# First-layer chunks of a DLRM cross-interaction kernel: every chunk in three rounded passes

**Trace summary.** The page is one execution under the profiler, slowest core; times in us unless marked ns, Lnnn a source line. Parts: engine busy times, 40 slices in busy tenths (PEclk is TensorE's granted clock), DMA queues, the critical chain, the costliest instruction groups (busy, mean ns, idle before and its releaser), DMA issues. The chain is left out here.

```text
span 1281.6 us, 21328 instructions
## 1 busy us (share of the span) xinstructions
PE 1240.0 (97%) x5562; PEld 976.0 (76%) x5562; DVE 1013.5 (79%) x770; ACT 1012.1 (79%) x3636; POOL 920.6 (72%) x962
## 2 busy tenths in 40 slices
PE   6879999999999999999999999999999999999998
PEld 6557777877787777877778777877778777877777
DVE  2467887789868898788877889788887988688991
ACT  1557888788778898788877898788887889788951
POOL 7698887788788877788786878778886888741200
PEclk9899999999999999999999999999999999999999
DMA  6645555555555556546555566545565555543100
GB/s 206 159 61 81 80 80 80 78 43 55 74 78 79 80 79 80 76 27 70 71 80 79 79 80 77 42 47 78 80 80 79 77 55 54 66 69 8 40 17 1
DMA packets 798856, 90.63 MB, mean 71 GB/s; under 512 B 770537, under 2 KB 777193, under 8 KB 798529
## 3 DMA queue, kind: packets, MB, share of 16 engines
q1 hardware_dynamic: 788222, 84.50, 50.5%
q0 software_dynamic: 10240, 2.58, 1.7%
q10 hardware_dynamic: 322, 2.82, 0.6%
HBM read 76.55 MB, written 8.72 MB: 67 GB/s over the span
## 5 line engine op out<-in xcount | busy, mean ns | idle before, releaser
L610 ACT ACTIVATE scaled<-ring,x0r 128x128 f32<-128x128 f32 x3456 | 963.1, 441 | 194.7 <-PE ring L902 173.1
L769 DVE TENSOR_REDUCE x<-scaled 128x64 f32<-128x2560 f32 x256 | 719.2, 2810 | 0.1
L898 PE MATMUL ring<-W1h,x1h 128*128 128x512 f32 (+1 forms) x1280 | 572.2, 447 | 14.1 <-DVE scaled L752 11.4
L902 PE MATMUL ring<-W1h,x1l 128*128 128x512 f32 (+1 forms) x1280 | 496.5, 388 | 0.0
L899 PE MATMUL ring<-W1l,x1h 128*128 128x512 f32 (+1 forms) x1280 | 495.8, 387 | 0.0
L752 DVE TENSOR_TENSOR scaled<-ring,x0r 128x512 f32<-128x512 f32 x384 | 263.3, 686 | 208.4 <-PE ring L902 200.8
L454 POOL DMA_INDIRECT emb<-in_tables,idx x320 | 310.6, 971 | 80.2 <-issue 77.0
L466 POOL TENSOR_TENSOR moved<-moved 128x512 f32<-128x512 f32 (+1 forms) x217 | 280.6, 1294 | 62.0 <-DMA moved<-rows 60.9
L898 PEld LDWEIGHTS ring<-W1h,x1h 128*128 128x128 f32 x1280 | 241.9, 189 | 102.8 <-DVE scaled L752 29.9
L899 PEld LDWEIGHTS ring<-W1l,x1h 128*128 128x128 f32 x1280 | 242.1, 189 | 59.3 <-issue 20.6
L902 PEld LDWEIGHTS ring<-W1h,x1l 128*128 128x128 f32 x1280 | 241.0, 188 | 50.7 <-DVE x1l L732 0.4
(11 more groups left out here) (78 smaller groups left out, 409.3 us busy)
## 6 DMA issues: line engine op xcount, KB each, us to landing
moved<-rows SPq DMA_DIRECT2D x96, 512.0 KB, 5.5
moved<-rows SPq DMA_DIRECT2D x93, 78.0 KB
rows<-emb SPq DMA_DIRECT2D x96, 72.0 KB
emb<-in_tables,idx POOLq DMA_INDIRECT x320
moved<-rows SPq DMA_DIRECT2D x64, 40.0 KB
W<-in_w SPq DMA_DIRECT2D x1, 2496.0 KB, 10.1
W<-in_w ACTq DMA_DIRECT2D x1, 2496.0 KB, 12.9
x0r<-rows SPq DMA_DIRECT2D x124, 19.5 KB, 12.0
```

The source lines that it names most:

```text
L610: last = nc.scalar.activation(scaled[:, i % 2, pair, :, j2], ring[u % RING][:, (f - a) * CROSS:(f - a + 1) * CROSS], ACT.Copy, scale=x0r[: ...
L769: nc.vector.tensor_reduce(x2[:, i % X2_RING, cols], scaled[:, i % 2, :, cols, :].rearrange("p q m j -> p m q j"), AX.XY, ALU.add).then_inc ...
L898: nc.tensor.matmul(dst, x1h[:, g % 2, c], W1h[:, w], start=True, stop=False)
L902: nc.tensor.matmul(dst, x1l[:, g % 2, c], W1h[:, w], start=False, stop=True).then_inc(unit_made, 1)
```

**Old kernel.**

- time, median of 3 runs: 1281.01 us (1279.04 to 1286.13)
- profiled execution, time / span: 1283.41 us / 1281.6 us
- mean granted TensorE clock, share of full speed: 0.992
- TensorE (PE) busy: 1240.0 us, 97%
- VectorE (DVE) busy: 1013.5 us, 79%
- ScalarE (ACT) busy: 1012.1 us, 79%
- GpSimd (POOL) busy: 920.6 us, 72%
- a full-precision chunk (x_ps<-moved,W), two records each: 104.3 us in 200 records
- VectorE's subtraction of 128 x 512 for x1l, mean: 681 ns
- ScalarE's copy of 128 x 512 to x1h, mean: 621 ns
- TensorE's waits for VectorE's scaling, whole span: 11.4 us in 28 times

**Task.**

```python
def cross(x0, filters):                 # x0: b x 39 x 16
    xk, outs = x0, []
    for W in filters:                   # f0: 39*39 x 128, f1 and f2: 128*39 x 128
        z = jnp.einsum('bfd,bgd->bfgd', x0, xk).reshape(b, f * g, d)
        cur = jnp.einsum('bpd,pm->bmd', z, W)
        outs.append(cur)
        xk = cur
    return jnp.sum(jnp.concatenate(outs, axis=1), axis=-1)      # b x 384
z = cross(e, [f0, f1, f2])
h = jnp.concatenate([z, dense_ctx], axis=1)
h = jnp.maximum(h @ W_top1 + b_top1, 0.0)
h = jnp.maximum(h @ W_top2 + b_top2, 0.0)
y = h @ W_top3
```

**Patch.** All chunks of the first layer, except those of the very first group, take rounded passes: GpSimd still splits the even ones, ScalarE makes the rounded part of the odd ones (`high_odd`) and VectorE their rest (`low_odd`), at fixed places among their units. `pairs_h` and `pairs_l` become a ring of 4 places, and chunk 6 keeps a place of its own; chunks 5 and 6 go one unit later. W0 and the identity move into `gram`, which is unused at first. ScalarE issues W2's load after its first `high_odd`. The x0r of group two is transposed by TensorE from the rows in SBUF, in slot 2, where four DMAs fetched it. In the tail `result(0)` comes after `hidden1(1)`.

```diff
...
@@ -65,8 +67,12 @@
 PRODUCT_ORDER = tuple(o for phase in PRODUCTS_IN_PHASE for o in phase)
 FIRST_LAYER_AT_FIRST = {1: {4: 0, 6: 1, 8: 2}, 2: {0: 3, 1: 4, 2: 5, 4: 6}}
-FIRST_LAYER_AT = ({4: 0, 7: 1}, {1: 2, 4: 3, 7: 4}, {1: 5, 3: 6}, {})
+FIRST_LAYER_AT = ({4: 0, 7: 1}, {1: 2, 4: 3, 7: 4}, {2: 5, 4: 6}, {})
 HIGH_X1_AT = (2, 6)
+HIGH_ODD_AT = {(3, 3): 1, (0, 1): 3, (1, 6): 5}
+LOW_ODD_AT = {(3, 4): 1, (0, 4): 3, (1, 4): 5}
+TURN_X0R_AT = (2, 5)
+COPY_X0R_AT = (2, 7)
 LOW_X1_AT = (2, 4)
@@ -130,14 +136,14 @@
         x1h = sb("x1h", [128, 2, GROUP_COLS], F32R)
         x1l = sb("x1l", [128, 2, GROUP_COLS], F32R)
-        W0h = sb("W0h", [128, SPLIT, CROSS], F32R)
-        W0l = sb("W0l", [128, SPLIT, CROSS], F32R)
-        pairs_h = sb("pairs_h", [128, SPLIT, GROUP_COLS], F32R)
-        pairs_l = sb("pairs_l", [128, SPLIT, GROUP_COLS], F32R)
-        W0 = sb("W0", [128, CHUNKS, CROSS])
-        eye = sb("eye", [128, 128])
+        W0h = sb("W0h", [128, CHUNKS, CROSS], F32R)
+        W0l = sb("W0l", [128, WHOLE, CROSS], F32R)
+        pairs_h = sb("pairs_h", [128, PAIR_RING + 1, GROUP_COLS], F32R)
+        pairs_l = sb("pairs_l", [128, PAIR_RING, GROUP_COLS], F32R)
         W2 = sb("W2", [128, FIELDS, CROSS])
         gram = sb("gram", [128, FIELDS + 1, TILE_B])
+        W0 = gram[:, 0:CHUNKS, :]
+        eye = gram[:, CHUNKS, :]
         x2 = sb("x2", [128, X2_RING, CROSS])
...
@@ -258,6 +266,18 @@
             return products_made, (n - 1) * CHUNKS + before + 1
 
+        def pair_place(g, o):
+
+            return PAIR_RING if o == WHOLE else (WHOLE * (g % 2) + o) % PAIR_RING
+
+        def place_used(n, o):
+
+            if o == WHOLE:
+                return pairs_used, n * CHUNKS
+            if o >= PAIR_RING:
+                return pairs_used, n * CHUNKS + o - PAIR_RING + 1
+            return pairs_used, (n - 1) * CHUNKS + o + WHOLE - PAIR_RING + 1
+
         def product_parts(g, o):
@@ -268,9 +288,9 @@
 
         def x0r_ready(t, g):
-            if isinstance(t, int) and t == 0 and g == 0:
-                return x0r_copied, 1
-            return x0r_in[g % 2], (t * (GROUPS // 2) + g // 2 + g % 2) * SLOTS_G * 16
+            if isinstance(t, int) and t == 0 and g < 2:
+                return x0r_copied, g + 1
+            return x0r_in[g % 2], (t * (GROUPS // 2) + g // 2) * SLOTS_G * 16
 
...
@@ -363,25 +383,26 @@
                     sp.wait_ge(pairs_used, CHUNKS)
                 else:
-                    sp.wait_ge(pairs_low, (n - 1) * SPLIT)
+                    sp.wait_ge(stacked_in, (n - 1) * 2 * 16)
                 rest_dma(sp, g)
 
             def stack_group(t, g):
 
                 n = t * GROUPS + g
                 sp.wait_ge(pairs_high, n * SPLIT)
-                sp.dma_start(pairs_h[REST:2 * REST, SPLIT - 1, :].bitcast(F32), pairs_h[0:REST, SPLIT - 1, :].bitcast(F32)
+                sp.dma_start(pairs_h[REST:2 * REST, PAIR_RING, :].bitcast(F32), pairs_h[0:REST, PAIR_RING, :].bitcast(F32)
                              ).then_inc(stacked_in, 16)
                 sp.wait_ge(pairs_low, n * SPLIT)
-                sp.dma_start(pairs_h[2 * REST:3 * REST, SPLIT - 1, :].bitcast(F32), pairs_l[0:REST, SPLIT - 1, :].bitcast(F32)
+                sp.dma_start(pairs_h[2 * REST:3 * REST, PAIR_RING, :].bitcast(F32), rest[:, 1, :]
                              ).then_inc(stacked_in, 16)
 
             def x0r_slots(t, g, slots):
 
                 n = t * GROUPS + g
+                if isinstance(n, int) and n < 2:
+                    return
                 for j in slots:
-                    if not (isinstance(n, int) and n < 2):
-                        sp.wait_ge(gram_made, (n - 2) * SLOTS_G + j + 1)
+                    sp.wait_ge(gram_made, (n - 2) * SLOTS_G + j + 1)
                     sp.dma_start(x0r[:, g % 2, j, 0:FIELDS],
...
@@ -469,19 +490,20 @@
                 n = t * GROUPS + g
                 pool.wait_ge(*product_made(n, o))
-                if not (isinstance(n, int) and n < 2):
-                    pool.wait_ge(pairs_used, (n - 1) * CHUNKS + o + 1)
+                if not (isinstance(n, int) and n < 2 and (o < PAIR_RING or o == WHOLE)):
+                    pool.wait_ge(*place_used(n, o))
 
             def high_pair(g, o):
-                height, q = chunk_rows(o), o // SPLIT_EVERY
+                height, q = chunk_rows(o), pair_place(g, o)
                 pool.tensor_copy(pairs_h[0:height, q, :], product_parts(g, o)[1][0:height, :]).then_inc(pairs_high, 1)
 
             def low_pair(t, g, o):
                 n = t * GROUPS + g
-                height, q = chunk_rows(o), o // SPLIT_EVERY
-                pool.wait_ge(pairs_high, (n - 1) * SPLIT + q + 1)
-                pool.tensor_tensor(pairs_l[0:height, q, :], product_parts(g, o)[1][0:height, :],
-                                   pairs_h[0:height, q, :].bitcast(F32), ALU.subtract).then_inc(pairs_low, 1)
+                height, q = chunk_rows(o), pair_place(g, o)
+                product = product_parts(g, o)[1][0:height, :]
+                low = product.bitcast(F32R) if o == WHOLE else pairs_l[0:height, q, :]
+                pool.wait_ge(pairs_high, (n - 1) * SPLIT + o // SPLIT_EVERY + 1)
+                pool.tensor_tensor(low, product, pairs_h[0:height, q, :].bitcast(F32), ALU.subtract).then_inc(pairs_low, 1)
 
...
@@ -583,12 +606,12 @@
 
             act.wait_ge(w0_summed, 1)
-            nc.scalar.activation(W0h[:], W0[:, 0:CHUNKS:SPLIT_EVERY, :], ACT.Copy).then_inc(w0_high, 1)
-
-            def copy_x0r():
-                act.wait_ge(x0r_turned, 1)
+            nc.scalar.activation(W0h[:], W0, ACT.Copy).then_inc(w0_high, 1)
+
+            def copy_x0r(g):
+                act.wait_ge(x0r_turned, g + 1)
                 act.wait_ge(ones_set, 1)
-                nc.scalar.activation(x0r[:, 0, :, 0:FIELDS],
+                nc.scalar.activation(x0r[:, g, :, 0:FIELDS],
                                      misc_ps[:, 0:SLOTS_G * FIELDS].rearrange("p (j f) -> p j f", f=FIELDS),
@@ -599,6 +622,14 @@
                     act.wait_ge(unit_made, (n - 1) * SLOTS_G * UNITS)
                 nc.scalar.activation(x1h[:, g % 2, :], x1_ps[:], ACT.Copy).then_inc(x1_high, 1)
+
+            def high_odd(t, g, o):
+                n = t * GROUPS + g
+                act.wait_ge(*product_made(n, o))
+                if not (isinstance(n, int) and n < 2 and o < PAIR_RING):
+                    act.wait_ge(*place_used(n, o))
+                nc.scalar.activation(pairs_h[:, pair_place(g, o), :], product_parts(g, o)[1], ACT.Copy
+                                     ).then_inc(odd_high, 1)
 
@@ -628,10 +659,11 @@
             for i in range(len(BLOCKS)):
                 base_dma(act, 0, i, first_base_in)
+            copy_x0r(0)
+            high_x1(0, 0)
+            high_odd(0, 1, 1)
             act.wait_ge(w1_low, UNITS)
             act.dma_start(W2[:], w2).then_inc(w1_in, 16)
-            copy_x0r()
-            high_x1(0, 0)
 
@@ -648,6 +680,13 @@
                             elif place == (i, u) and not first:
                                 copy_gram(t - 1, slot)
+                        if first and (i, u) == COPY_X0R_AT:
+                            copy_x0r(1)
+                        if (j, u) in HIGH_ODD_AT:
+                            o = HIGH_ODD_AT[j, u]
+                            go = g + 1 + (j == 3)
+                            if (go < GROUPS or left):
+                                high_odd(t + go // GROUPS, go % GROUPS, o)
                         if HIGH_X1_AT == (j, u) and (g + 1 < GROUPS or left):
@@ -683,9 +722,9 @@
             high_sums(slice(0, 1), 512, BATCH)
             high_sums(slice(1, 3), 512, BATCH - TILE_B)
-            hidden2(0)
             act.wait_ge(s3_copied, 2 * TILES)
             high_sums(slice(1, 3), BATCH - TILE_B, BATCH)
+            hidden2(0)
             hidden1(1)
...
@@ -705,10 +744,10 @@
 
             dve.wait_ge(w0_high, 1)
-            nc.vector.tensor_tensor(W0l[:], W0[:, 0:CHUNKS:SPLIT_EVERY, :], W0h[:].bitcast(F32), ALU.subtract
+            nc.vector.tensor_tensor(W0l[:], W0[:, 0:WHOLE, :], W0h[:, 0:WHOLE, :].bitcast(F32), ALU.subtract
                                     ).then_inc(w0_low, 1)
-            dve.wait_ge(w0_low, 1)
-            nc.vector.tensor_copy(W0h[0:REST, SPLIT - 1, :], W0l[0:REST, SPLIT - 1, :].bitcast(F32)).then_inc(w0_low, 1)
+            nc.vector.tensor_tensor(W0h[0:REST, WHOLE, :], W0[0:REST, WHOLE, :], W0h[0:REST, WHOLE, :].bitcast(F32),
+                                    ALU.subtract).then_inc(w0_low, 1)
 
@@ -732,6 +771,13 @@
                                         ALU.subtract).then_inc(x1_low, 1)
 
+            def low_odd(t, g, o):
+                n = t * GROUPS + g
+                dve.wait_ge(odd_high, (n - 1) * ODD + o // 2 + 1)
+                q = pair_place(g, o)
+                nc.vector.tensor_tensor(pairs_l[:, q, :], product_parts(g, o)[1], pairs_h[:, q, :].bitcast(F32),
```

(76 more changed lines are left out.)

**Outcome.** New time over old: 1.0564, so slower.

The changed kernel takes 1353.22 us (median of 4 runs, 1351.66 to 1359.55) against 1281.63 us of the kernel before: 1.0564 times as long, 95% interval 1.0539 to 1.0589. It is slower by 72 us where 1266 us was forecast. The profiled execution spans 1350.2 us, with a mean granted TensorE clock of 0.967 (0.992 before).

A forecast was written before the change was run, and what follows sets the result against it. The prediction took TensorE to bound the steady stretch (busy 695.5 of 700 us) and summed 1281 - 17 (TensorE) + 6 (given back) - 3 (start) - 1 (tail) = 1266 us, range 1257 to 1280.

The forecast's parts named there:

- three copies on ScalarE: On ScalarE, per group: three added copies of about 0.62 us each, fitting on average into about 104 us free of 700.
- three subtractions on VectorE: On VectorE, per group: three added subtractions of about 0.68 us each, fitting on average into about 113 us free of 700.
- a wait at the start: ScalarE's first scalings, begun at 44.88 us before, now first need GpSimd's second product of group two.
- The gain on TensorE: First layer, 31 of 32 groups: three rounded passes replace each of 93 full-precision products, saving about 0.18 us each, 17 us.
- What ScalarE and VectorE give back: At group ends without chunks, VectorE holds TensorE up longer: 0.2 to 0.3 us a group, 6 us lost.
- The start and the tail: Start: -3 us, a 5.1 us slow-DMA wait removed against ScalarE's later first scaling; tail: -1 us from its order.
- The way to slower: Copy and subtraction around each group's end, about 1.3 us, fully exposed in 31 groups: 40 us, about 1299 us; slower 0.11.

**Why the prediction was wrong.**

**The main cause.** The change rewrites one wait in SyncE's queue: the rest rows of the next group may be loaded only once both stacked parts of chunk 6 have landed, since the low part now lies in the rest rows themselves. That takes about 4.5 us a group, and the x0r loads stand behind it in the same queue. x0r then comes late: ScalarE waited 92.1 us for it in 19 groups, where it had waited 8.4 us in 3. Meanwhile ScalarE and VectorE can't scale, the five banks stay full, and TensorE stands still: it waited 76.1 us for ScalarE's scaling, where it had waited 1.7 us. With this wait alone put into the old kernel it took 1355.2 us against 1280.5 us (1.059, interval 1.0571 to 1.0609), as much as the whole change cost (1353.2 us). With one x0r load put ahead of the wait in the changed kernel, the time fell to 1296.0 us.

**The step that failed.** The prediction listed what the change adds as three copies on ScalarE, three subtractions on VectorE and a wait at the start, and took the rest of the path as it was. The edited waits of SyncE and GpSimd were not priced at all. They were in the diff, and the trace of before had the row that gives them a price: the four x0r loads of a group took 17.4 us of the queue, and the queue then rested for only 2.7 us before its next round (2.5 to 3.5 us in two thirds of the rounds, 4.4 to 7.4 us in the others). A wait of 4.5 us doesn't fit into 2.7 us, so such a round grows by about 1.8 us, an estimate from these two rows. The mean round grew by more, from 36.5 to 39.6 us, so the rows of before gave the sign and not the size. Where the difference comes from, no run shows.

**The second tie.** The ring of four places, shared by even and odd chunks, makes GpSimd wait for TensorE's chunk 0 of the same group before it can split chunk 4. That was not priced either. Given five places for these chunks instead of four, and nothing else, the changed kernel took 1339.3 us, 14 us less; given them together with the x0r load ahead of the wait it took 1266.4 us, 30 us less than with that load alone. So neither is enough by itself, and together they give 87 us, more than the 57 and 14 us that each gives alone. With both ties loosened in this way, the kernel is faster than before by 1.2% (ratio 0.9885, 0.9855 to 0.9914). Both kernels with five places leave the sums of x2 out of the tower to make room, with tower work of the same size in their place. That this time is close to the forecast of 1266 us is partly luck: some terms came out smaller and some larger, as told below.

**The clock.** A stall costs more than its length. After a stall of 6.4 us the granted clock was 0.50 to 0.52, the 1.2 GHz level, for the first 4 us of work (490 to 494 us), and 1.00 behind them. TensorE was busy 1251.6 us in the changed kernel at a mean clock of 0.967, and 1222.2 us with both ties loosened at 0.993, for the same 5659 matmul records. I put these 29 us down to the lower clock. The Trainium skill, on the page "TensorE: Matmul & The Clock Gate", section "HAM oscillation — how this bites in real kernels", describes a kernel whose waits for DMA put the array back to its low clock at every round. The trace agrees in kind: the stall shown, which goes back to a late DMA, was followed by the clock of 0.50.

**The gain on TensorE.** It was forecast at 0.18 us for each of 93 odd chunks, 17 us. An odd chunk's three passes took 0.69 us in the changed kernel, as forecast. With both ties loosened TensorE's busy time fell from 1240.0 to 1222.2 us, 17.8 us, but that is not all the chunks' doing: 5.1 and 2.0 us of it lie ahead of the first and behind the last product of the third layer, where the granted clock rose too (0.96 to 0.97 and 0.93 to 0.97). Between these two products, at a clock of 1.00, TensorE's busy time fell by 10.8 us, where the 79 odd chunks in it at 0.18 us would give 14. So the mechanism held, and about three quarters of its size is seen.

**What ScalarE and VectorE give back.** It was forecast at 6 us, as VectorE holding TensorE up longer where a group ends. With both ties loosened, the stretch from the first to the last product of the third layer shrank by 6.8 us where 79 odd chunks would give 14, so about 7 us are missing. The number is near and the mechanism is not: TensorE's idle time there grew by only 4.0 us, and its waits for VectorE's scaling fell, from 9.6 us in 24 times to 3.6 in 4. New were waits of 5.0 us for VectorE's subtractions of the odd chunks, and those for ScalarE grew from 1.7 to 6.0 us. The other 3 us are the smaller gain in busy time above. The added work was also dearer than forecast: the subtractions took 0.94 us in the mean in the changed kernel and 1.03 us with both ties loosened (forecast 0.68), ScalarE's copies 0.71 and 0.77 us (forecast 0.62).

**The start and the tail.** ScalarE's first scaling was delayed, from 44.88 to 51.97 us, and GpSimd's first product came 5.2 us sooner, as forecast. With both ties loosened the first third-layer product came 7.4 us sooner; about 2 us of that is the gain of the first tile's odd chunks, so 5 us against 3 forecast. The tail shrank by 2.8 us against 1 forecast; 2.0 us of that is TensorE's busy time at the higher clock. In the changed kernel as it is, the start lost 10.2 us, and with both ties loosened it lost nothing, so they bind in the first tile already.

**The way to slower** that the prediction named had the copy and the subtraction at each group's end fully exposed, about 1299 us (its terms add up to 1300). It was not the one that came true: with the copies and subtractions all in place but both ties loosened, the kernel took 1266.4 us. In the changed kernel ScalarE was the engine waited for, but it was waiting for x0r itself.

**Why the wait could not hide.** The Trainium skill says on the page "DMA: Bandwidth & Descriptors", section "Anatomy of one DMA — SWDGE (gpsimd) path", there for GpSimd's DMAs, that DMA engines don't wait on semaphores and that any such wait happens on the issuing sequencer before dispatch; the trace agrees: nothing behind the waiting loads of the rest rows was issued in SyncE's queue in the 4.45 us of one round.

What stays open: no run has the low part of chunk 6 in a place of its own with the old wait back, and none has five places with the sums of x2 in the tower.

**What to carry to other kernels.**

Price every edited wait in the engine or DMA queue that carries it, the issuing queue above all: read its round in the timeline, and what it issues behind the wait, before adding up the compute engines. A wait for a buffer's reuse belongs behind the loads that the next stage needs first. Shared places that save memory tie their writers to their readers; ask how far ahead the writer ran before.

**What the runs showed of the hardware.**

Four x0r loads of 19.5 KB each, made of 4-byte elements, take 16 to 17 us of SyncE's queue in most rounds, with long waits between them or short ones: 17.37 us in a round of the kernel before, which has 158.5 us of waits for gram products from 400 to 1100 us, and 17.17 us in one of the changed kernel, which has 73.2 us of them. With one load ahead of the landing wait, that one was issued in 0.45 us, and the three behind the wait took 11.95 us. That the issue is held back by loads not yet drained is my reading of these rows; no run here measured it by itself.
